# Slice attention in a ViT tower kernel: weighted sums with the tokens stationary, small products on both halves of the rows, and the next pair's normalising on ScalarE

## The chip, the cores and the metric

The kernel runs as one program on one core of one Trainium2 chip. The metric is the device time of one execution in microseconds. Shorthand of the profile: PE is TensorE (PEld its weight loads), DVE is VectorE, ACT is ScalarE, POOL is GpSimd, SP is SyncE. PSUM banks are called by their number, 0 to 7. "Step" below always means one step of the slice stage.

## What is computed

The input is 128 images of 3x224x224. A vision transformer of four layers makes 197 rows of 128 numbers of each, a class row is put before them (198 rows), and two residual blocks follow: a "slice" attention and a mixture of experts. The change lies in the slice attention alone, which is, for each image (N = 198 rows, 8 heads of width 64, M = 32 slices):

```
x_mid  = layernorm(h) @ Wx.T + bx          # per head, 64 wide
fx_mid = layernorm(h) @ Wfx.T + bfx
w      = softmax((x_mid @ Wslice.T + bslice) / temperature)     # N x 32 per head
norm   = sum of w over the N rows
token  = (fx_mid.T @ w).T / (norm + 1e-5)                       # 32 x 64 per head
q, k, v = token @ Wq.T, token @ Wk.T, token @ Wv.T
out_slice = softmax(q @ k.T * 64**-0.5) @ v
h += (w @ out_slice, heads side by side) @ Wout.T + bout
```

## The kernel before, in words

All images stay on the core in one buffer `H`, as two tiles of 99 rows for each image. The work goes by pairs of images (`NPAIR` = 64), so a pair has four tiles `t` of 99 rows. The program has four stages: embedding and tower (to about 5,297 us in the profiled execution), the tower's last normalising (to about 5,469 us), the slice stage (to about 6,357 us), and the experts.

In the slice stage every engine runs a function `slice_step(p, b)` of its own, 64 steps of it in the middle of a fill and a drain, two to a turn of a loop. Order on an engine is the order of the code; between engines there are only counters, each raised by the last instruction of a piece of work (`then_inc`) and waited for by number (`wait_ge`). A step works on several pairs at once: "first" functions on pairs p + 2 to p + 4, "second" on p + 1, "third" on p.

The steps of one pair, with the lines of PE's instruction in the kernel before:

- DVE `stats` (L731 to L741): mean and variance of the four tiles; POOL raises variance + epsilon to the power -1/2 (`rstd`, L538). DVE `first_b` (`norm_out`, L745) writes the normalised tiles `x1e`.
- PE `first_t` (L1916) turns them, ACT copies them to `yT`, PE `first_l` (L1923) makes the logits: four products of 256 columns. DVE `first_c` (L1101) adds the bias and takes them out of PSUM, `first_max` (L1107) takes the greatest, POOL subtracts it (L674), ACT takes the exponential (L1504), DVE sums (L1111) and inverts (L1114), POOL multiplies (L677): the weights `Lw`, 99 x 256 for each tile.
- PE `second_sums` (L1936): weights stationary, tokens moving (129 columns, the last is a one and gives `norm`). DVE `second_a` (L1120 to L1127) divides by `norm`: `Tp`. PE `second_sumsT` (L1953) turns `Tp`, ACT copies it to `TpT`. PE `second_tokens` (L1962) multiplies by Wfx; DVE `second_b` (L1136) adds the bias: `tok`. PE `second_tokensT` (L1971, four transposes), ACT copy `tokT`; PE `second_keys` (L1977, 64 rows, 512 columns, with `mqk`, the product of Wq and Wk), ACT copy `AT`; PE `second_values` (L1984, with `wvo`, Wv and Wout in one) and `second_scores` (L1992), both with 64 of the 128 rows. ACT copies the values to `Us`. DVE `second_c` adds the mask (L1143), takes the greatest (L1146) and scales it to a bias (L1148); ACT takes four exponentials (L1520).
- PE `second_weights` (L1946) turns `Lw`; ACT copies it to `wT`.
- PE `third_probs` (L2001) turns the exponentials, ACT copies them to `ET`, PE `third_values` (L2008), DVE `third_b` (L1158) divides: `Gs`; PE `third_out` (L2018, in two halves), DVE `third_c` (L1164) adds to `H`. POOL adds the row `bout` to `H` (L671).

On POOL a step is: L671, L674, L677, L538. On ACT: `ET`, `TpT`, `wT`, exponential of `Lw`, `tokT`, `AT`, `yT`, `Us`, four exponentials of `Sm`. The orders of PE and DVE stand with the change below.

## Time and profile before

| | us |
|---|---|
| median of 3 runs | 6617.59 |
| lowest and highest | 6613.19, 6618.93 |
| the profiled execution, its own time | 6617.78 |
| its span | 6616.0 |

| engine | busy us | share |
|---|---|---|
| PE | 6311.6 | 95% |
| DVE | 5387.1 | 81% |
| ACT | 4608.7 | 70% |
| POOL | 2313.9 | 35% |

The shares are means over four stages with different limits. In the slice stage the profile shows each group of matmuls of one function as one row; an fp32 matmul counts as two instructions, a transpose as one. A matmul's end is modelled, so the length of a group is best read from its start to the start of the next group.

### The profile page before, as it was taken

Reading aid. Unit: us, or ns where it says so; the run is one execution under the profiler, and the core shown is the slowest. Engines: PE = TensorE matmul, PEld = TensorE weight load, DVE = VectorE, ACT = ScalarE, POOL = GpSimd, SP = SyncE. Lnnn points to the kernel's source line nnn. Section 1 sums busy time; section 2 is a strip of 40 time slices with the busy share of each in tenths; the row PEclk is TensorE's granted clock in tenths of the full one; section 3 lists DMA queues with packets and bytes.
Section 4 is the critical chain, followed back from the end, with each engine's and each line's share of the span. In section 5 each row is a group of like instructions: output and inputs, shape, how many; then the busy total and the mean of one; then the engine's idle time right before and its main releaser. Section 6 shows DMA issues by size and latency. Waiting matters only on the chain.

```text
span 6616.0 us, 206953 instructions
## 1 busy us (share of the span) xinstructions
PE 6311.6 (95%) x61394; PEld 5060.5 (76%) x61394; DVE 5387.1 (81%) x17489; ACT 4608.7 (70%) x9664; POOL 2313.9 (35%) x2000
## 2 busy tenths in 40 slices
PE   8999999999999999999999999999999908999988
PEld 8977777777777777877777777777777806888855
DVE  2288888878888887788888878888887797888855
ACT  2277777777777777777777777777777764554564
POOL 0122222264222223622222255222223684444432
PEclk9999999999999999999999999999999958999989
DMA  8744444403444442044444402444442000000002
GB/s 253 245 134 128 130 131 127 114 3 88 131 128 130 128 131 56 11 135 131 127 131 128 125 3 80 128 131 128 131 129 62 0 13 0 0 0 0 0 17 64
DMA packets 561637, 617.05 MB, mean 93 GB/s; under 512 B 86548, under 2 KB 511632, under 8 KB 561488
## 3 DMA queue, kind: packets, MB, share of 16 engines
q1 hardware_dynamic: 561490, 615.28, 33.3%
q8 instruction: 69, 1.13, 0.1%
q14 instruction: 78, 0.64, 0.0%
HBM read 394.28 MB, written 220.60 MB: 93 GB/s over the span
## 4 chain that ended last, share of the span: by engine, by line
PE 92%; issue 3%; DVE 2%; POOL 1%; ACT 1%; POOLq 0%; DVEq 0%; ACTq 0%
PE ps L1683 14%; PE ps L1658 13%; PE ps L1698 13%; PE ps L1846 7%; PE ps L1837 5%; PE ps L1592 4%; PE ps L1724 4%; PE ps L1630 3%; PE ps L1739 3%; PE ps L1625 3%; PE ps L1623 3%; PE ps L2018 2%; PE ps L1923 2%; PE ps L1936 2%; PE ps L1671 1%
## 5 line engine op out<-in xcount | busy, mean ns | idle before, releaser
L1333 ACT ACTIVATE U<-ps 99x396 f32<-99x396 f32 x4096 | 1996.6, 501 | 748.0 <-PE ps L1683 698.0
L808 DVE TENSOR_REDUCE mx<-ps 99x2 f32<-99x394 f32 x4096 | 2206.6, 563 | 223.6 <-PE ps L1658 192.8
L1683 PE MATMUL ps<-QK 112*99 112x198 f32 x8192 | 1575.2, 284 | 10.5 <-ACT QK L1323 6.7
L1658 PE MATMUL ps<-QK 96*99 96x198 f32 x8192 | 1571.0, 284 | 4.9 <-DVE mx L808 4.6
L1658 PEld LDWEIGHTS ps<-QK 96*99 96x99 f32 x8192 | 1055.8, 167 | 327.7 <-issue 199.1
L544 POOL TENSOR_TENSOR arstd<-ave,half 99x4 f32<-99x4 f32 x256 | 260.8, 1019 | 2977.8 <-DVE ave L779 2977.8
L1683 PEld LDWEIGHTS ps<-QK 112*99 112x99 f32 x8192 | 1042.0, 166 | 300.2 <-issue 144.4
L1698 PE MATMUL ps<-U 99*32 99x198 f32 (+1 forms) x16384 | 957.7, 340 | 0.1
L538 POOL TENSOR_TENSOR rstd<-ve,half 99x4 f32<-99x4 f32 x448 | 461.3, 1030 | 581.9 <-DVE ve L741 397.8
L1698 PEld LDWEIGHTS ps<-U 99*32 99x32 f32 (+1 forms) x16384 | 390.9, 109 | 218.0 <-ACT U L1333 2.1
L1846 PE MATMUL ps<-w,U 128*99 128x128 f32 x4096 | 489.4, 273 | 0.0
L1846 PEld LDWEIGHTS ps<-w,U 128*99 128x99 f32 x4096 | 456.9, 166 | 1.2 <-issue 0.7
L1323 ACT ACTIVATE QK<-ps 32x792 fp32r<-32x792 f32 x512 | 422.1, 824 | 17.1 <-PE ps L1671 4.4
L1410 ACT ACTIVATE U<-ps,cols 128x396 f32<-128x396 f32 x512 | 300.5, 591 | 171.2 <-PE ps L1837 168.9
L1837 PE MATMUL ps<-yT,w 128*128 128x396 f32 x1024 | 393.4, 508 | 2.3 <-ACT yT L1402 2.3
L554 POOL TENSOR_TENSOR H<-H,fbrow 99x512 f32 (+1 forms) x256 | 326.8, 1277 | 104.6 <-ACT z L1418 100.7
L554 POOL TENSOR_TENSOR H<-H,pbrow 99x512 f32 (+1 forms) x256 | 327.0, 1278 | 48.4 <-POOL z L566 47.9
L1724 PE MATMUL ps<-ident,oraw 128*99 128x128 f32 x2048 | 327.4, 282 | 1.3 <-ACT oraw L1339 1.3
L758 DVE SCALAR_TENSOR_TENSOR parts<-ps,cols,parts 128x396 fp32r<-128x396 f32 x512 | 319.1, 624 | 6.4 <-issue 5.3
L1739 PE MATMUL ps<-wpj,onT 128*99 128x128 f32 x2048 | 309.2, 273 | 0.0
L911 DVE TENSOR_TENSOR H<-H,ps 99x512 f32 (+1 forms) x256 | 176.1, 688 | 155.3 <-PE ps L1846 155.3
L1592 PE MATMUL ps<-U,wc 128*128 128x196 f32 x1536 | 277.8, 331 | 19.4 <-POOL M L532 19.4
(190 smaller groups left out, 11413.6 us busy)
## 6 DMA issues: line engine op xcount, KB each, us to landing
parts_d<-parts SPq DMA_DIRECT2D x256, 792.0 KB, 3.3
QK<-parts_d SPq DMA_DIRECT2D x1536, 99.0 KB, 2.3
QK<-parts_d SPq DMA_DIRECT2D x3072, 49.5 KB, 2.1
U<-in_patches SPq DMA_DIRECT2D x128, 588.0 KB, 4.8
out_h<-H SPq DMA_DIRECT2D x128, 96.0 KB, 1.8
w<-in_fc_w SPq DMA_DIRECT2D x8, 128.0 KB
wqkv<-in_qkv_w SPq DMA_DIRECT2D x4, 192.0 KB
wc<-in_conv_w SPq DMA_DIRECT2D x1, 384.0 KB
```

The costliest lines, as they stand in the source:

```text
L538: nc.gpsimd.tensor_tensor(rstd[:, b, :], ve[:, b, :], half[:, :], ALU.pow).then_inc(s_pw, 1)
L554: nc.gpsimd.tensor_tensor(H[:, ds(p * 4, 4), :], H[:, ds(p * 4, 4), :], row[:, :].unsqueeze(1).to_broadcast([TT, 4, DIM]), ALU.add).then_i ...
L808: nc.vector.reduce_max(mx[:, qt, 2 * t:2 * t + 2], bank(S_BANK + u % 2, TT, W2).rearrange("p (e m) -> p e m", e=2)[:, :, 0:VT], AX.X).then ...
L1333: nc.scalar.activation(PT[:, v, :], bank(T_BANK + v % 2, TT, W2), ACT.Exp, scale=SCALE).then_inc(probs_ready, 1)
L1592: last = nc.tensor.matmul(bank(b % 2, 128, NPATCH), wc[:, c, :], patch[:, b, c, :], start=(c == 0), stop=(c == KCH - 1))
L1658: last = nc.tensor.matmul(ps[0:TT, S_BANK + u % 2, e * NT:(e + 1) * NT], QK[0:96, b, t, 0, jj * NT + qt * TT:jj * NT + (qt + 1) * TT], QK[ ...
L1683: last = nc.tensor.matmul(ps[0:TT, T_BANK + v % 2, e * NT:(e + 1) * NT], QK[0:112, sb_, t, 1 + e, sj * NT + kt * TT:sj * NT + (kt + 1) * T ...
L1698: last = nc.tensor.matmul(ps[32 * i:32 * i + 32, O_BANK, g * NT:(g + 1) * NT], Vx[0:K, vb, 2 * vj + kt, 4 * g + i, :], PT[0:K, 2 * w + i / ...
L1724: last = nc.tensor.transpose(ps[0:TT, R_BANK, (2 * qt + g) * DIM:(2 * qt + g + 1) * DIM], oraw[:, g * NT + qt * TT:g * NT + (qt + 1) * TT] ...
L1739: last = nc.tensor.matmul(ps[0:TT, R_BANK, qt * DIM:(qt + 1) * DIM], onT[:, qt * TT:(qt + 1) * TT], wpj[:, :], start=True, stop=True)
L1837: nc.tensor.matmul(bank(2 + c, 128, W2), w1[:, c * 128:(c + 1) * 128], yT[:, :], start=True, stop=True).then_inc(mlp_hidden, 1)
L1846: last = nc.tensor.matmul(ps[0:TT, 4 + 3 * b, t * DIM:(t + 1) * DIM], gT[:, b, c, t * TT:(t + 1) * TT], w2[:, c, :], start=(c == 0), stop= ...
```

## The change

It does the following in the slice stage, and prepares `mqk` and `wvo` on 128 rows (two copies of Wq and Wv are loaded for it, 16 loads in place of 14).

- `second_sums` has the tokens stationary and the weights moving: four products of 256 columns, which come out already turned. `second_sumsT`, its copy's source and DVE's `Tp` are gone; ACT copies the sums straight to `TpT`.
- `norm` comes from ACT: the copy `wT` is four instructions of 198 columns, each with an accumulated sum (`snorm`). DVE's `seps` now reads `snorm`, which lies in SBUF. The division moves behind the tokens: DVE writes `pre` and then `tok` with a further instruction.
- Two heads' tokens lie side by side on 128 rows: `second_tokensT` is two transposes, `tokT` and `AT` are 128 x 256, `second_keys` one product of 256 columns with a block-diagonal `mqk`, and `second_values` and `second_scores` run their products alternately on rows 0 to 63 and 64 to 127, into two banks. Scores go to banks 6 and 7 and come before the values.
- `mqk` carries -1/8, so that the scores come out negative and scaled; the mask is subtracted, the least taken, and `nmx` is gone.
- DVE's `norm_out` is replaced by a small instruction `sshift` (-mean times rstd) on DVE and four instructions on ACT.

```diff
-            def first_b(p, b):
-                dve.wait_ge(sl_normedT, START + p - 1)
-                dve.wait_ge(sl_sums, START + p - 1)
-                norm_out(p, b, x1e[:, b], sl_rstd, sl_normed)
+            def first_shift(p, b):
+                dve.wait_ge(sl_rstd, START + p + 1)
+                dve.wait_ge(sl_normed, START + p - 1)
+                nc.vector.scalar_tensor_tensor(out=sshift[:, b, :], in0=mv[:, b, :, 0], scalar=-1.0, in1=rstd[:, b, :],
+                                               op0=ALU.mult, op1=ALU.mult).then_inc(sl_shift, 1)
...
             def second_a(p):
-                dve.wait_ge(sl_sums, START + p + 1)
-                tv = ps[:, 3:5, 0:2 * (DIM + 1)].rearrange("p b (c n) -> p b c n", n=DIM + 1)
-                nc.vector.tensor_scalar(seps[:, :].rearrange("p (b c) -> p b c", b=2), tv[:, :, :, DIM], 1e-5, None,
-                                        ALU.add).then_inc(sl_norm_eps, 1)
+                dve.wait_ge(sl_weightsT_in, START + p + 1)
+                nc.vector.tensor_scalar(seps[:, :], snorm[:, :], 1e-5, None, ALU.add).then_inc(sl_norm_eps, 1)
                 dve.wait_ge(sl_norm_eps, START + p + 1)
                 nc.vector.reciprocal(srec[:, :], seps[:, :]).then_inc(sl_norm_inverted, 1)
+            def second_b(p):
+                dve.wait_ge(sl_tokens, START + p + 1)
+                for k in range(4):
+                    last = nc.vector.scalar_tensor_tensor(out=pre[:, k, :], in0=bfx[:, k % 2, :], scalar=snorm[:, k:k + 1],
+                                                          in1=ps[:, 4, k * SD:(k + 1) * SD], op0=ALU.mult, op1=ALU.add)
+                last.then_inc(sl_mean, 1)
+                dve.wait_ge(sl_mean, START + p + 1)
                 dve.wait_ge(sl_norm_inverted, START + p + 1)
-                dve.wait_ge(sl_meanT, START + p)
-                dve.wait_ge(sl_tokens_in, START + p)
-                nc.vector.tensor_tensor(Tp[:, :, :].rearrange("p (b c) n -> p b c n", b=2), tv,
-                                        srec[:, :].rearrange("p (b c) -> p b c", b=2).unsqueeze(3)
-                                        .to_broadcast([128, 2, 2, DIM + 1]), ALU.mult).then_inc(sl_mean, 1)
-            def second_b(p):
-                dve.wait_ge(sl_tokens, START + p + 1)
                 dve.wait_ge(sl_tokensT, START + p)
-                for k in range(4):
-                    last = nc.vector.scalar_tensor_tensor(out=tok[:, k, :], in0=bfx[:, k % 2, :], scalar=Tp[:, k, DIM:DIM + 1],
-                                                          in1=ps[:, 4, k * SD:(k + 1) * SD], op0=ALU.mult, op1=ALU.add)
-                last.then_inc(sl_tokens_in, 1)
+                nc.vector.tensor_tensor(tok[:, :, :], pre[:, :, :], srec[:, :].unsqueeze(2).to_broadcast([128, 4, SD]),
+                                        ALU.mult).then_inc(sl_tokens_in, 1)
             def second_c(p):
                 dve.wait_ge(sl_scores, START + p + 1)
                 dve.wait_ge(sl_probsT, START + p)
-                nc.vector.tensor_tensor(Sm[:, :, :], bank(4, 128, 512).rearrange("p (k n) -> p k n", k=4),
-                                        smask[:, :].unsqueeze(1).to_broadcast([128, 4, 128]), ALU.add).then_inc(sl_scores_masked, 1)
+                nc.vector.tensor_tensor(Sm[:, :, :].rearrange("p (j k) n -> p k j n", j=2),
+                                        ps[:, 6:8, 0:256].rearrange("p k (j n) -> p k j n", j=2),
+                                        smask[:, :].unsqueeze(1).unsqueeze(1).to_broadcast([128, 2, 2, 128]),
+                                        ALU.subtract).then_inc(sl_scores_masked, 1)
                 dve.wait_ge(sl_scores_masked, START + p + 1)
-                nc.vector.reduce_max(rmx[:, :], Sm[:, :, :], AX.X).then_inc(sl_score_max, 1)
-                dve.wait_ge(sl_score_max, START + p + 1)
-                nc.vector.tensor_scalar(nmx[:, :], rmx[:, :], -(float(SD) ** -0.5), None, ALU.mult).then_inc(sl_score_negmax, 1)
+                nc.vector.tensor_reduce(rmx[:, :], Sm[:, :, :], AX.X, ALU.min).then_inc(sl_score_min, 1)
...
+            def first_b(p, b):
+                act.wait_ge(sl_shift, START + p + 1)
+                act.wait_ge(sl_normedT, START + p - 1)
+                act.wait_ge(sl_sums, START + p - 1)
+                for t in range(4):
+                    last = nc.scalar.activation(x1e[:, b, t, 0:DIM], H[:, ds(p * 4 + t, 1), :].rearrange("p a d -> p (a d)"),
+                                                ACT.Identity, bias=sshift[:, b, t:t + 1], scale=rstd[:, b, t:t + 1])
+                last.then_inc(sl_normed, 1)
             def first_x(p):
                 act.wait_ge(sl_normedT, START + p + 1)
                 act.wait_ge(sl_logits, START + p)
                     act.wait_ge(sl_probsT, START + p + 1)
                     copy(ET[:, :], bank(5, 128, 512), sl_probsT_in)
                 if S:
-                    act.wait_ge(sl_meanT, START + q + 1)
+                    act.wait_ge(sl_sums, START + q + 1)
                     act.wait_ge(sl_tokens, START + q)
-                    copy(TpT[:, :], bank(3, 128, 512), sl_meanT_in)
+                    copy(TpT[:, :].rearrange("p (i n) -> p i n", i=2), ps[:, 3:5, 0:SL], sl_meanT_in)
                     act.wait_ge(sl_weightsT, START + q + 1)
                     act.wait_ge(sl_out, START + q - 1)
-                    copy(wT[:, 1 - b, :, :], ps[:, 6:8, 0:W2], sl_weightsT_in)
+                    act.wait_ge(sl_tokens_in, START + q)
+                    for k in range(4):
+                        last = nc.scalar.activation(wT[:, 1 - b, k % 2, k // 2 * NT:(k // 2 + 1) * NT],
+                                                    ps[:, 6 + k % 2, k // 2 * NT:(k // 2 + 1) * NT],
+                                                    ACT.Identity, accum_out=snorm[:, k:k + 1])
+                    last.then_inc(sl_weightsT_in, 1)
+                if Z:
+                    first_b(p + 3, 1 - b)
                 if F:
                     act.wait_ge(sl_shifted, START + p + 3)
                     nc.scalar.activation(Lw[:, b, :, :], Lw[:, b, :, :], ACT.Exp).then_inc(sl_exp, 1)
                 if S:
                     act.wait_ge(sl_tokensT, START + q + 1)
                     act.wait_ge(sl_scores, START + q)
-                    copy(tokT[:, :], bank(3, SD, 512), sl_tokensT_in)
+                    copy(tokT[:, :], bank(3, 128, 256), sl_tokensT_in)
                     act.wait_ge(sl_keys, START + q + 1)
-                    copy(AT[:, :], bank(4, SD, 512), sl_keys_in)
+                    copy(AT[:, :], bank(4, 128, 256), sl_keys_in)
                 if Z:
                     first_x(p + 3)
                 if S:
                     act.wait_ge(sl_values, START + q + 1)
                     act.wait_ge(sl_mixed, START + q)
-                    copy(Us[:, :, :], bank(3, 128, 512).rearrange("p (k n) -> p k n", k=4), sl_values_in)
-                    act.wait_ge(sl_score_negmax, START + q + 1)
+                    copy(Us[:, :, :].rearrange("p (j k) n -> p k j n", j=2), ps[:, 3:5, 0:256].rearrange("p k (j n) -> p k j n", j=2), sl_values_in)
+                    act.wait_ge(sl_score_min, START + q + 1)
                     act.wait_ge(sl_prob_sums_inverted, START + q)
                     for k in range(4):
-                        last = nc.scalar.activation(Sm[:, k, :], Sm[:, k, :], ACT.Exp, bias=nmx[:, k:k + 1],
-                                                    scale=float(SD) ** -0.5, accum_out=asum[:, k:k + 1])
+                        last = nc.scalar.activation(Sm[:, k, :], Sm[:, k, :], ACT.Exp, bias=rmx[:, k:k + 1],
+                                                    scale=-1.0, accum_out=asum[:, k:k + 1])
                     last.then_inc(sl_probs, 1)
...
                 for i in range(2):
-                    for c in range(2):
-                        for t in range(2):
-                            last = nc.tensor.matmul(ps[:, 3 + i, c * (DIM + 1):(c + 1) * (DIM + 1)],
-                                                    Lw[:, b, 2 * i + t, c * 128:(c + 1) * 128], x1e[:, b, 2 * i + t, :],
-                                                    start=(t == 0), stop=(t == 1))
+                    for t in range(2):
+                        last = nc.tensor.matmul(ps[:, 3 + i, 0:SL], x1e[:, b, 2 * i + t, 0:DIM], Lw[:, b, 2 * i + t, :],
+                                                start=(t == 0), stop=(t == 1))
                 last.then_inc(sl_sums, 1)
             def second_weights(p, b):
                 pe.wait_ge(sl_weightsT_in, START + p)
+                pe.wait_ge(sl_scores_masked, START + p)
                 for c in range(2):
                     for t in range(4):
                         last = nc.tensor.transpose(ps[:, 6 + c, t * TT:(t + 1) * TT], Lw[:, b, t, c * 128:(c + 1) * 128],
                                                    ident[0:TT, 0:TT])
                 last.then_inc(sl_weightsT, 1)
-            def second_sumsT(p):
-                pe.wait_ge(sl_mean, START + p + 1)
-                for k in range(4):
-                    last = nc.tensor.transpose(ps[:, 3, k * 128:(k + 1) * 128], Tp[:, k, 0:DIM], ident[:, :])
-                last.then_inc(sl_meanT, 1)
...
+            def of(k):
+                return slice(k % 2 * SD, (k % 2 + 1) * SD)
             def second_tokensT(p):
                 pe.wait_ge(init_done, 1)
                 pe.wait_ge(sl_tokens_in, START + p + 1)
-                for k in range(4):
-                    last = nc.tensor.transpose(ps[0:SD, 3, k * 128:(k + 1) * 128], tok[:, k, :], ident[:, :])
+                for j in range(2):
+                    last = nc.tensor.transpose(ps[:, 3, j * 128:(j + 1) * 128],
+                                               tok[:, 2 * j:2 * j + 2, :].rearrange("p k d -> p (k d)"), ident[:, :])
                 last.then_inc(sl_tokensT, 1)
             def second_keys(p):
                 pe.wait_ge(init_done, 1)
                 pe.wait_ge(sl_tokensT_in, START + p + 1)
-                nc.tensor.matmul(bank(4, SD, 512), mqk[:, :], tokT[:, :], start=True, stop=True).then_inc(sl_keys, 1)
+                nc.tensor.matmul(bank(4, 128, 256), mqk[:, :], tokT[:, :], start=True, stop=True).then_inc(sl_keys, 1)
             def second_values(p):
-                for k in range(4):
+                for j in range(2):
                     for i in range(4):
-                        h = 4 * (k % 2) + i
-                        last = nc.tensor.matmul(ps[32 * i:32 * i + 32, 3, k * DIM:(k + 1) * DIM],
-                                                tokT[:, k * 128 + 32 * i:k * 128 + 32 * i + 32],
-                                                wvo[:, h, :], start=True, stop=True)
+                        for k in (0, 1):
+                            last = nc.tensor.matmul(ps[32 * i:32 * i + 32, 3 + k, j * DIM:(j + 1) * DIM],
+                                                    tokT[of(k), j * 128 + 32 * i:j * 128 + 32 * i + 32],
+                                                    wvo[of(k), 4 * k + i, :], start=True, stop=True)
                 last.then_inc(sl_values, 1)
             def second_scores(p):
+                pe.wait_ge(sl_weightsT_in, START + p + 1)
                 pe.wait_ge(sl_keys_in, START + p + 1)
-                for k in range(4):
-                    last = nc.tensor.matmul(ps[:, 4, k * 128:(k + 1) * 128], AT[:, k * 128:(k + 1) * 128],
-                                            tokT[:, k * 128:(k + 1) * 128], start=True, stop=True)
+                for j in range(2):
+                    for k in (0, 1):
+                        last = nc.tensor.matmul(ps[:, 6 + k, j * 128:(j + 1) * 128], AT[of(k), j * 128:(j + 1) * 128],
+                                                tokT[of(k), j * 128:(j + 1) * 128], start=True, stop=True)
                 last.then_inc(sl_scores, 1)
```

PE, in the loop's steady step, before; `ps` is PSUM, the other names are the operands:

```order
L1923 MATMUL ps<-wcomb,yT 99x256 x4
L1936 MATMUL ps<-x1e,Lw 128x129 x8
L2001 MATMUL ps<-ident,Sm 128x128 x4
L1946 MATMUL ps<-ident,Lw 128x99 x8
L1953 MATMUL ps<-ident,Tp 128x128 x4
L2008 MATMUL ps<-Us,ET 128x128 x4
L1962 MATMUL ps<-wfxT,TpT 32x64 x16
L2018 MATMUL ps<-Gs,wT 99x128 x4
L1971 MATMUL ps<-ident,tok 64x128 x4
L2018 MATMUL ps<-Gs,wT 99x128 x4
L1977 MATMUL ps<-tokT,mqk 64x512
L1916 MATMUL ps<-ident,x1e 128x99 x4
```

After that come L1984 (x16) and L1992 (x4). The same step of PE in the changed kernel, from the sums on:

```order
L1953 MATMUL ps<-Lw,x1e 128x256 x4
L2018 MATMUL ps<-ident,Sm 128x128 x4
L1963 MATMUL ps<-ident,Lw 128x99 x8
L2025 MATMUL ps<-Us,ET 128x128 x4
L1973 MATMUL ps<-wfxT,TpT 32x64 x16
L2035 MATMUL ps<-Gs,wT 99x128 x4
L1985 MATMUL ps<-ident,tok 128x128 x2
L2035 MATMUL ps<-Gs,wT 99x128 x4
L1992 MATMUL ps<-tokT,mqk 128x256
L1934 MATMUL ps<-ident,x1e 128x99 x4
L2009 MATMUL ps<-tokT,AT 128x128 x4
L1999 MATMUL ps<-wo,tokT 32x128 x16
```

The transposes of the sums are gone, those of the tokens are two, and the scores (L2009) stand ahead of the values (L1999).

DVE, from the mask of one step to the tokens of the next, before:

```order
L1143 TENSOR_TENSOR Sm<-ps,smask 128x512
L1146 TENSOR_REDUCE rmx<-Sm 128x4
L1148 TENSOR_SCALAR nmx<-rmx 128x4
L1101 TENSOR_TENSOR Lw<-ps,bcomb 99x1024
L1120 TENSOR_SCALAR seps<-ps 128x4
L1123 RECIPROCAL srec<-seps 128x4
L1127 TENSOR_TENSOR Tp<-ps,srec 128x516
L1107 TENSOR_REDUCE gmx<-Lw 99x32
L1152 RECIPROCAL arec<-asum 128x4
L1158 TENSOR_TENSOR Gs<-ps,arec 128x512
L1136 SCALAR_TENSOR_TENSOR tok<-bfx,Tp,ps 128x64 x4
L745 TENSOR_SCALAR x1e<-H,mv,rstd 99x128 x4
```

The same stretch of DVE in the changed kernel, from the aggregates on:

```order
L738 BN_AGGR mv<-bnst 99x2 x4
L743 TENSOR_SCALAR ve<-mv 99x4
L1106 TENSOR_TENSOR Lw<-ps,bcomb 99x1024
L1098 SCALAR_TENSOR_TENSOR sshift<-mv,rstd 99x4
L1112 TENSOR_REDUCE gmx<-Lw 99x32
L1153 RECIPROCAL arec<-asum 128x4
L1159 TENSOR_TENSOR Gs<-ps,arec 128x512
L1124 TENSOR_SCALAR seps<-snorm 128x4
L1126 RECIPROCAL srec<-seps 128x4
L1132 SCALAR_TENSOR_TENSOR pre<-bfx,snorm,ps 128x64 x4
L1138 TENSOR_TENSOR tok<-pre,srec 128x256
L1116 TENSOR_REDUCE gsum<-Lw 99x32
```

`seps` and `srec` have moved from before the greatest (`gmx`) to behind `Gs`; the statistics (ending in `ve`) have moved from before the mask to between the mask and the next logits; `sshift` stands between the logits and `gmx`.

## Rows read from the trace of the kernel before

**Rows 1.** PE in one step, in order of time: start us, length us, engine, line, operation.

```profile
5784.10 1.97 PE L1923 MATMUL ps<-wcomb,yT 128*99 128x256 f32 x8
5785.91 1.96 PE L1936 MATMUL ps<-x1e,Lw 99*128 99x129 f32 x16
5787.70 0.60 PE L2001 MATMUL ps<-ident,Sm 128*128 128x128 f32 x4
...
5789.07 0.66 PE L1953 MATMUL ps<-ident,Tp 128*128 128x128 f32 x4
5789.56 1.06 PE L2008 MATMUL ps<-Us,ET 128*128 128x128 f32 x8
...
5791.46 1.12 PE L2018 MATMUL ps<-Gs,wT 128*99 128x128 f32 x8 [0.26 <-DVE Gs L1158]
5792.41 0.60 PE L1971 MATMUL ps<-ident,tok 128*64 128x128 f32 x4
5792.85 1.04 PE L2018 MATMUL ps<-Gs,wT 128*99 128x128 f32 x8
5793.85 1.04 PE L1977 MATMUL ps<-tokT,mqk 64*64 64x512 f32 x2
...
5795.31 1.08 PE L1984 MATMUL ps<-wo,tokT 64*32 64x128 f32 x32
5796.31 1.16 PE L1992 MATMUL ps<-tokT,AT 64*128 64x128 f32 x8
5797.40 0.46 PE L1923 MATMUL ps<-wcomb,yT 128*99 128x256 f32 x1
```

**Rows 2.** DVE in the same step, in order of time.

```profile
5784.21 0.69 DVE L1143 TENSOR_TENSOR Sm<-ps,smask 128x512 f32<-128x512 f32 x1 [0.73 <-PE ps L1992]
...
5786.11 1.22 DVE L1101 TENSOR_TENSOR Lw<-ps,bcomb 99x1024 f32<-99x1024 f32 x1 [0.26 <-PE ps L1923]
...
5790.71 0.69 DVE L1158 TENSOR_TENSOR Gs<-ps,arec 128x512 f32<-128x512 f32 x1 [0.49 <-DVE arec L1152]
5791.32 0.85 DVE L1136 SCALAR_TENSOR_TENSOR tok<-bfx,Tp,ps 128x64 f32<-128x64 f32 x4
...
5795.33 0.86 DVE L731 BATCH_NORM_STATS2 bnst<-H 99x6 f32 x4
...
5796.65 0.23 DVE L741 TENSOR_SCALAR ve<-mv 99x4 f32<-99x4 f32 x1
```

**Rows 3.** POOL around the same step, in order of time.

```profile
5794.94 1.91 POOL L677 TENSOR_TENSOR Lw<-Lw,grec 99x1024 f32<-99x1024 f32 x1 [2.81 <-DVE grec L1114]
5796.96 1.02 POOL L538 TENSOR_TENSOR rstd<-ve,half 99x4 f32<-99x4 f32 x1
5797.95 1.27 POOL L671 TENSOR_TENSOR H<-H,borow 99x512 f32 x1
```

**Rows 4.** The last normalising: POOL and DVE side by side, in order of time.

```profile
5459.87 1.18 POOL L648 TENSOR_TENSOR x1e<-x1e,wnorm 99x512 f32<-99x512 f32 x1
5459.94 1.13 DVE L1028 SCALAR_TENSOR_TENSOR fshift<-mv,rstd 99x4 f32<-99x4 f32 x1
```

**Rows 5.** DVE between the two steps of a turn of the loop.

```profile
5772.88 1.23 DVE L1101 TENSOR_TENSOR Lw<-ps,bcomb 99x1024 f32<-99x1024 f32 x1 [0.32 <-PE ps L1923]
```

**Rows 6.** DVE, the last instruction before the slice stage.

```profile
5468.83 0.42 DVE L1078 TENSOR_TENSOR bcomb<-bcomb,rtemp 99x256 f32<-99x256 f32 x1
```

**Rows 7.** ACT: a copy of keys in the slice stage.

```profile
5794.92 0.59 ACT L1487 ACTIVATE AT<-ps 64x512 f32<-64x512 f32 x1 [1.22 <-PE ps L1977]
```

**Rows 8.** ACT in the experts' stage: normalising on ACT, and a copy with a sum.

```profile
6440.88 1.65 ACT L1548 ACTIVATE x1e<-H,gshift,rstd 99x128 f32 x4 [1.92 <-DVE gshift L1221]
6442.43 0.31 ACT L1557 ACTIVATE zT<-ps 128x198 f32<-128x198 f32 x1
```

**Rows 9.** PE in the drain of the slice stage, in order of time.

```profile
6331.31 3.78 PE L1936 MATMUL ps<-x1e,Lw 99*128 99x129 f32 x16 [0.87 <-DVE Sm L1143]
```

**Rows 10.** The same stretch: us, each engine's busy time (instructions), clock granted to PE.

```profile
6331.00:6332.00 1.00, 0.69 (x3) 0.72 (x4) 0.93 (x3) 0.00 (x0) 0.00 (x0) 0.60 0.00 0
```

64 lines of the change are left out of this document (34 added, 30 removed).

## The prediction

> **What bounds the kernel now.** First I read the busy table and the chain that ended last: PE is busy 95% of the span and 92% of the chain is PE's. That is a mean over four stages, so I then read one step of the slice stage in order of time, engine by engine. A step runs from one L1923 to the next, 5784.10 to 5797.40, so 13.30 us [rows 1]. PE has something in flight nearly all of it, but not all of that is work: it waits for `Gs` before L2018 [rows 1], and small waits hide in the distances between starts. The reader is to see that PE's queue holds nearly everything, that DVE is next (81% over the span), and that nothing else is near.
>
> **What the change takes from PE.** By distances between starts [rows 1]: the turning of the sums (L1953 to L2008) 0.49 goes; the token transposes are two for four, half of 0.44 (L1971 to L2018), so 0.22; the keys have 256 columns for 512, half of the two passes, which took nearly all of 0.97 or 1.04: 0.43 by the columns; scores and values each issue as many products, and only if the two row halves run side by side does each lose half of its columns' time, again some 0.43 each. The four products of the new sums are like the four of L1923 in columns and rows, 1.81 against 1.79 for the sums of today: nothing. Together 2.0 us, and 13.3 - 2.0 = 11.3 us a step if every wait stayed as hidden as now.
>
> That row halves run side by side no row shows. The nearest is L1984: 16 products of 128 columns on four column quarters take 1.00 us (to L1992), no longer than the four products over all columns of L1992, 1.09 [rows 1]; quarters of the columns do overlap fourfold. So bounds for the scores are 0.66 and 1.09 us, and I take 0.66. The Trainium skill, "TensorE: Matmul & The Clock Gate", Part 3 (packing small matmuls), says that products on distinct row groups run concurrently; by it the sum is the same 0.66, and without it the step is longer by 0.43 (a rival below).
>
> **Which wait ends last then.** With PE shorter, the dependences decide, and here DVE's new order and POOL matter. Let V be the end of `ve`. From V one can go around:
>
> 1. POOL starts the power 0.08 after V (5796.88 to 5796.96) and adds the row to `H` (L671) from 0.99 later, for 1.27: until V + 2.34 [rows 2, 3].
> 2. DVE does the logits (1.22) [rows 2] and then `sshift`, which has two operands in SBUF. How such an instruction fares beside POOL the last normalising shows [rows 4]: `fshift` has the same form; it started 0.07 after POOL's L648 and ended at 5461.07, where POOL ended at 5461.05; it lasted 1.13 us. `ve`, with one SBUF source, did likewise: it ended at 5796.88, POOL's L677 at 5796.85 [rows 2, 3]. So `sshift` waits for the end of L671, V + 2.36, whenever it starts after it. The Trainium skill, "SBUF — State Buffer", section on the two separate sides of SBUF, says the same as a rule: an exclusive lock, kept for the whole instruction by whoever starts first. The trace agrees, by 1.13 us [rows 4].
> 3. The greatest, as many elements as the logits, so about 1.2: to M = V + 3.5. POOL then subtracts for 1.91 (L677 has that shape [rows 3]), to V + 5.5.
> 4. Meanwhile `Gs` ends by about V + 4.4. `seps`, which used to read PSUM, now has one source in SBUF, as `ve` has, and so it waits for POOL too: V + 5.5. This is the new wait that nothing in the listing of the change shows.
> 5. The reciprocal 0.2, four `pre` 0.85 like the four `tok` [rows 2], and `tok` itself, 128 x 256 with both operands in SBUF, 0.42 [rows 6] (POOL is idle then): V + 7.0.
> 6. PE: two transposes 0.22, half of `third_out` 0.95, with starts of 0.05 to 0.1: keys at V + 8.3 [rows 1].
> 7. Copy of the keys: it started 1.07 after L1977 [rows 1, 7], less 0.43 for the columns, and lasted 0.59 for 512 columns, for 256 about 0.38: V + 9.3. Scores at V + 9.5; the mask started 1.20 after L1992 (5784.21 is 13.30 before the next, and 5796.31 the start [rows 1, 2]), less 0.43: V + 10.2.
> 8. Mask 0.73, least 0.63 until the statistics start, statistics to `ve` 1.32 (5795.33 to 5796.65), `ve` at most 0.23 [rows 2]: 2.9. Next V: V + 13.1.
>
> So a step with both waits takes 13.1 us: of 2.0 gained on PE only 0.2 is left. Without the wait of `sshift`, M is at V + 2.5, POOL's subtraction ends at V + 4.4, when `Gs` is just done, so both waits vanish and about 1 us goes from the loop: 12.1 us.
>
> **Does `sshift` start ahead of L671?** DVE's next instruction starts up to 0.08 before the end of the last if it waits for nothing, so `sshift` starts at V - 0.08 + 1.22 - 0.08 = V + 1.06, and L671 starts at V + 1.07. It is on the edge. But this holds in one step of two alone: between the steps of two turns of the loop the logits came 0.32 after DVE's instruction before them [rows 5], and then `sshift` is at V + 1.46 and loses surely. I take one step lost and one won, 12.6 us in the mean, 0.70 less than 13.30. The fill and drain leave 62 full steps: 43 us. Around it: two memsets, two more small loads under the stage before, ACT in place of DVE in the fill, under 1 us together, and I take nothing.
>
> **ACT.** It gains four instructions of 99 x 128 in 1.65 us [rows 8] and has four copies of 198 columns, 0.31 each plus the reading of the sum [rows 8], for one of 792: about 2 us more a step for an engine busy 70% of the span, so it doesn't become the bound by its sum. By its order it could: its exponential of `Lw` starts when POOL's subtraction ends, V + 5.5, and takes, by the 0.59 for 512 columns [rows 7], at most 1.2: V + 6.7, and the transposed tokens are ready only at about V + 7.6. The normalising now stands ahead of that exponential, and it is not held up, since `sshift` is done at V + 2.4 at the latest. That cover is 0.9 us wide; what exceeds it goes on the loop. If the normalising were late, POOL's add of the row and the next transposes would wait for it; both come half a step later.
>
> The sum is against the profiled execution, 6617.78 us with a span of 6616.0, which is 0.2 above the median of the runs, 6617.59. 6617.6 - 43 = 6574.6, and I say 6574 us.
>
> **Rivals.**
>
> - Both waits in every step. `sshift` loses the edge, since POOL reads its operands as soon as it starts. For it: a lead of 0.07 was enough for POOL [rows 4]. Against it: here the two start together. 13.1 us a step, 62 x 0.2 = 12: 6605 us.
> - No wait: `sshift` always wins, or the lock is kept shorter. Then PE's own chain bounds: L1923 and sums 3.6, to third values 1.37 (L2001 to L2008 less 0.49), to `Gs` 1.15, `Gs` 0.69, `seps` to `tok` 1.5, and from the transposes through scores and values 3.7 [rows 1, 2]: 12.1 to 12.2 us, 62 x 1.15 = 71: 6547 us. Against it: the later logits of every second step [rows 5].
> - Row halves don't overlap: plus 0.43 in the loop, 13.03 us in the mean, 62 x 0.27 = 17: 6601 us.
> - All waits stay hidden, 11.3 us a step: 62 x 2.0 = 124, 6494 us. Little speaks for it, since steps 5 to 7 are a chain in any case.
> - Slower: PE's clock. At the stage's drain PE had been idle for 0.87 us after groups on 64 rows, and the clock then granted fell from 2.4 to 1.2 GHz (0.60 in the mean of that microsecond [rows 10]); the sums took 3.78 us for 1.96 [rows 1, 9]. In the step of 13.1 us PE stands between the first half of `third_out`, which ends at about V + 5.4, and the token transposes at V + 7.05, for 1.7 us; in the short one for 0.7. If gaps of that kind bring the lower clock into each pair of steps, sums and logits alone cost 3.6 us more per pair, of which at most the 1.0 to 1.9 us of PE's waits hide a part. Between 0 and +1.3 us a step over 12.6; I take 1.3, 13.9 us: 62 x 0.6 = 37 slower, 6655 us. It decides if the gap of 1.7 us is there and the work around it does not keep the clock up.
>
> **How the numbers follow.** Chances: forecast 0.38, both waits always 0.25, no wait 0.12, row halves 0.08, all hidden 0.03, clock 0.14. A measurement of this kernel can tell about 0.2%, 13 us. Both-waits (6605, 12 us off) is faster by that bound in 0.13 of its 0.25, row halves in 0.05 of 0.08, so faster 0.38 + 0.13 + 0.12 + 0.05 + 0.03 = 0.71, within 0.15, slower 0.14. The range reaches from the no-wait case with 7 us of room, 6540, past both-waits by an error of 0.35 us a step, 22 us: 6627. It leaves out the clock and the fully hidden case, 0.17.
>
> **What the profile after would show.** Right: steps alternating near 13.1 and 12.1 us; `sshift` of about 0.9 to 1.1 us in one step of two and 0.13 in the other, ending with POOL's add of the row; `seps` of up to 1 us, ending with POOL's subtraction, in the same steps; idle time of PE before the token transposes with DVE's `tok` as its releaser; scores taking 0.66 and values about 0.6 from start to start; PE's share of the stage near 85% at a granted clock of 1.00. Wrong: `seps` at 0.16 us beside POOL's subtraction, scores at 1.1, or a granted clock under 0.95 within the stage, or a wait of PE ended by ACT instead (the exponential of `Lw` late before `tokT`).

## The result, and the profile after

The changed kernel takes 6604.96 us (median of 11 runs, 6590.13 to 6610.70), the kernel before 6616.37 us beside it (11 runs, 6609.56 to 6622.35): ratio 0.9981, 95% interval 0.9972 to 0.9990. That is 11 us faster where 43 were forecast. The time lies in the range and the direction was right, but three quarters of the gain did not come. The profiled execution took 6610.70 us, the slowest of the 11, with a span of 6608.7 us and a mean granted clock of 0.970 (6616.0 us and 0.974 before).

One step of the loop on PE, from the changed kernel's trace in order of time (start us, length us, engine, line, operation, tiles, count, idle time before and its releaser), and behind it the next step's two places of interest. It is the counterpart of [rows 1].

```profile
5772.33 1.97 PE L1941 MATMUL ps<-wcomb,yT 128*99 128x256 f32 x8
5774.14 1.89 PE L1953 MATMUL ps<-Lw,x1e 99*128 99x256 f32 x8
5775.87 0.60 PE L2018 MATMUL ps<-ident,Sm 128*128 128x128 f32 x4
...
5779.16 1.12 PE L2035 MATMUL ps<-Gs,wT 128*99 128x128 f32 x8 [0.26 <-DVE Gs L1159]
5781.72 0.62 PE L1985 MATMUL ps<-ident,tok 128*128 128x128 f32 x2 [1.45 <-DVE tok L1138]
5782.13 1.91 PE L2035 MATMUL ps<-Gs,wT 128*99 128x128 f32 x8
5783.84 1.06 PE L1992 MATMUL ps<-tokT,mqk 128*128 128x256 f32 x2
...
5785.47 0.72 PE L2009 MATMUL ps<-tokT,AT 64*128 64x128 f32 x8
5786.11 0.67 PE L1999 MATMUL ps<-wo,tokT 64*32 64x128 f32 x32
5786.77 1.97 PE L1941 MATMUL ps<-wcomb,yT 128*99 128x256 f32 x8
...
5796.10 0.41 PE L1985 MATMUL ps<-ident,tok 128*128 128x128 f32 x2 [1.29 <-DVE tok L1138]
5796.34 1.04 PE L2035 MATMUL ps<-Gs,wT 128*99 128x128 f32 x8
5797.22 0.60 PE L1992 MATMUL ps<-tokT,mqk 128*128 128x256 f32 x2
5797.65 0.51 PE L1934 MATMUL ps<-ident,x1e 99*128 99x99 f32 x4
...
5799.62 0.68 PE L1941 MATMUL ps<-wcomb,yT 128*99 128x256 f32 x2
```

The work taken from PE is gone as forecast: the scores take 0.64 us from start to start (5785.47 to 5786.11) for 1.09, the keys 0.43 (5797.22 to 5797.65) for about 1, and four of the token transposes have become two. But PE now stands before the token transposes for 1.45 us in one step and 1.29 in the next, until DVE's `tok`. And the two steps differ: 14.44 us (5772.33 to 5786.77) and 12.85 us (to 5799.62), where the step of [rows 1] takes 13.30; over the loop before the steps alternate between 13.29 and 13.38. In the long one the second half of `third_out` (L2035) lasts 1.91 us for 1.04 and the keys 1.06 for 0.60. The view by stretches of the same microseconds says why (stretch, length, busy time of PE, PEld, DVE, ACT, POOL with instructions, granted clock as a share of 2.4 GHz, DMA):

```profile
5781.00:5782.00 1.00, 0.28 (x2) 0.31 (x3) 0.96 (x3) 0.32 (x1) 0.00 (x0) 0.89 0.00 0
5782.00:5783.00 1.00, 1.00 (x7) 1.00 (x6) 0.96 (x2) 0.38 (x1) 0.00 (x0) 0.50 0.00 0
...
5784.00:5785.00 1.00, 1.00 (x5) 0.71 (x4) 0.69 (x1) 0.06 (x1) 1.00 (x1) 0.50 0.00 0
5785.00:5786.00 1.00, 0.98 (x12) 0.80 (x10) 0.00 (x0) 0.82 (x2) 0.08 (x1) 0.90 0.00 0
```

After the idle time of 1.45 us, as the token transposes begin, the clock falls to 1.2 GHz (0.50); it is still there two microseconds later, and back at 2.4 GHz before the scores. Of the 61 distances from one group of token transposes to the next, behind the first two, 21 are longer by such a fall (14.25 to 14.39 us for about 12.92), all of them behind an idle time of 1.45 to 1.47 us; none follows the shorter idle times (1.17 to 1.31 us), and behind ten more of the long ones the distance stays short. What decides between these and the 21 stays open.

DVE in the same step, in order of time, the counterpart of [rows 2]:

```profile
5774.48 0.17 DVE L743 TENSOR_SCALAR ve<-mv 99x4 f32<-99x4 f32 x1
5774.59 1.22 DVE L1106 TENSOR_TENSOR Lw<-ps,bcomb 99x1024 f32<-99x1024 f32 x1
5775.78 1.23 DVE L1098 SCALAR_TENSOR_TENSOR sshift<-mv,rstd 99x4 f32<-99x4 f32 x1
5776.94 1.21 DVE L1112 TENSOR_REDUCE gmx<-Lw 99x32 f32<-99x1024 f32 x1
...
5779.02 1.14 DVE L1124 TENSOR_SCALAR seps<-snorm 128x4 f32<-128x4 f32 x1
...
5781.15 0.42 DVE L1138 TENSOR_TENSOR tok<-pre,srec 128x256 f32<-128x256 f32 x1
...
5790.54 0.84 DVE L1098 SCALAR_TENSOR_TENSOR sshift<-mv,rstd 99x4 f32<-99x4 f32 x1
```

And POOL, the counterpart of [rows 3]:

```profile
5774.73 1.02 POOL L540 TENSOR_TENSOR rstd<-ve,half 99x4 f32<-99x4 f32 x1 [2.56 <-DVE ve L743]
5775.72 1.27 POOL L673 TENSOR_TENSOR H<-H,borow 99x512 f32 x1
5778.22 1.91 POOL L676 TENSOR_TENSOR Lw<-Lw,gmx 99x1024 f32<-99x1024 f32 x1 [1.23 <-DVE gmx L1112]
...
5790.10 1.27 POOL L673 TENSOR_TENSOR H<-H,borow 99x512 f32 x1
```

`sshift` works on four columns and lasts 1.23 us: it ends at 5777.01, POOL's add of the row at 5776.99. `seps`, four columns too, lasts 1.14 and ends at 5780.16, POOL's subtraction at 5780.13. In the next step `sshift` starts 0.44 after the add and lasts 0.84. The groups of DVE's and PE's instructions from 5500 to 6200 us (busy us, mean ns of one, idle time before them) show that both waits stand in nearly every step:

```profile
L1124 DVE TENSOR_SCALAR seps<-snorm 128x4 f32<-128x4 f32 x53 | 55.7, 1050 | 0.0
L1098 DVE SCALAR_TENSOR_TENSOR sshift<-mv,rstd 99x4 f32<-99x4 f32 x53 | 54.6, 1030 | 0.0
L1985 PE MATMUL ps<-ident,tok 128*128 128x128 f32 x104 | 23.9, 317 | 70.5 <-DVE tok L1138 70.5
```

PE's 70.5 us of waiting over 52 steps are 1.36 us each. For the loop as a whole, the distance from the third to the last group of logits is 814.75 us before (5502.81 to 6317.56) and 817.50 us in this execution (5497.23 to 6314.73): the loop has gained nothing, it lost 2.8 us. The fill and the drain did gain. The slice stage is taken here from DVE's last instruction ahead of it ([rows 6], 5468.83) to its last addition to `H`, in the kernel before:

```profile
6357.26 0.69 DVE L1164 TENSOR_TENSOR H<-H,ps 99x512 f32<-99x512 f32 x1 [3.82 <-PE ps L2018]
```

and in the changed kernel:

```profile
5465.83 0.42 DVE L1083 TENSOR_TENSOR bcomb<-bcomb,rtemp 99x256 f32<-99x256 f32 x1
...
6348.45 0.69 DVE L1165 TENSOR_TENSOR H<-H,ps 99x512 f32<-99x512 f32 x1 [3.83 <-PE ps L2035]
```

From that first line to the third logits it is 33.98 us before and 31.40 after, from the last logits to the second line 39.70 and 33.72: 2.6 us and 6.0 us gained. With the loop the stage gained 5.8 us. The other 1.5 us of the 7.3 us of span lie outside it: the stage starts 3.0 us earlier, and what follows it takes 1.5 us longer. The kernels of the experiments, alike ahead of the stage, reach the same instruction at 5462.8 to 5473.7 us, so the change has no claim on these.

### The profile page after: what moved, and what is told of

Same layout as the page of the kernel before. It is cut to its first block, busy times and chain, and to the rows that moved or that the text cites. A ratio compares the mean times of both kernels' runs of the same rounds, so it can differ in the third digit from the quotient of the medians.

```text
span 6608.7 us, 205862 instructions
## 1 busy us (share of the span) xinstructions
PE 6212.2 (94%) x60498; PEld 4981.3 (75%) x60498; DVE 5391.2 (82%) x17236; ACT 4703.9 (71%) x10368; POOL 2311.2 (35%) x2000
## 4 chain that ended last, share of the span: by engine, by line
PE 90%; DVE 4%; issue 3%; ACT 1%; POOL 1%; SPq 0%; DMA 0%; POOLq 0%; DVEq 0%; ACTq 0%
PE ps L1701 14%; PE ps L1676 13%; PE ps L1716 13%; PE ps L1864 7%; PE ps L1855 5%; PE ps L1610 4%; PE ps L1742 4%; PE ps L1648 3%; PE ps L1757 3%; PE ps L1643 3%; PE ps L1641 3%; PE ps L1941 2%; PE ps L1953 2%; PE ps L1689 1%; PE ps L1750 1%
```

## The experiments

Each kernel was timed four times beside the kernel before. The times expected for the first three were too high, for a reason that the filled kernel shows below.

**One wait or both.** In the first, `sshift` moves behind the greatest on DVE, where POOL's add of the row is over:

```
                 if F:
                     first_c(p + 2, b)
-                if Z:
-                    first_shift(p + 3, 1 - b)
                 if F:
                     first_max(p + 2, b)
+                if Z:
+                    first_shift(p + 3, 1 - b)
```

> The changed kernel with one edit: on DVE the small instruction sshift stands behind the greatest (gmx), not ahead of it. Theory A (DVE's sshift, released by POOL's power, always meets POOL's add of the row, and seps meets POOL's subtraction, because both engines want the same way into SBUF): sshift takes 0.13 to 0.25 us in place of 1.05, the greatest and POOL's subtraction come about 1.0 us earlier, seps then waits 0 to 0.2 us in place of 1.04, a step takes 12.0 to 12.3 us without a fall of the clock (now 12.85 and 12.98), and the kernel about 6555 to 6570 us. Theory B (the time goes to PE's clock alone, DVE's waits are hidden by something else): sshift short, but steps of 12.9 and 14.4 as now, about 6603 us. Theory C (ScalarE's exponential behind its normalising is what holds the tokens): steps not shorter than 12.8, with PE's wait ended by ACT.

Measured: 6530.61 us (6529.05 to 6543.27), ratio 0.9872 [0.9856, 0.9889], steps of 12.00 and 12.30 us. The steps and `sshift` are as expected, `seps` (0.29 us) waits a little more, and the time is 24 us under the lower end of the expectation.

The second leaves `sshift` alone and moves `seps` and the reciprocal behind the four `pre`:

```
             def second_a(p):
                 dve.wait_ge(sl_weightsT_in, START + p + 1)
-                nc.vector.tensor_scalar(seps...)
-                nc.vector.reciprocal(srec...)
             def second_b(p):
                 for k in range(4): ... pre ...
                 last.then_inc(sl_mean, 1)
+                nc.vector.tensor_scalar(seps...)
+                nc.vector.reciprocal(srec...)
```

> The changed kernel with one edit: on DVE seps and its reciprocal stand behind the four instructions pre, just ahead of tok. Theory A: sshift still waits, 1.05 us; seps starts 0.8 us later and waits that much less, 0.2 to 0.4 us in place of 1.04; tok is ready 0.8 us earlier in the step, the step takes 12.1 to 12.3 us without a fall of the clock, the kernel about 6560 to 6575 us. Theory B: steps as now, about 6603 us. Theory C: as now.

Measured: 6540.60 us (6538.68 to 6544.82), ratio 0.9887 [0.9871, 0.9904], steps of 12.17 and 12.30: again as expected in its steps, and 19 us under the lower end in its time. The third has both edits:

> The changed kernel with both edits: sshift behind the greatest, seps and its reciprocal behind pre. Theory A: neither waits for POOL, and PE's own chain is then the bound; it should not be much shorter than with one edit, 11.9 to 12.2 us a step, the kernel about 6550 to 6565 us. If DVE's waits were independent and added up, it would be 11.1 us and about 6500 us. Theory B: about 6603 us.

Measured: 6524.71 us (6523.19 to 6531.90), ratio 0.9867 [0.9850, 0.9883], steps of 12.10 us, 25 us under the lower end of the expected time. By its median this is the fastest kernel here, 80 us below the changed one.

The two groups in the kernel with `sshift` moved:

```profile
L1124 DVE TENSOR_SCALAR seps<-snorm 128x4 f32<-128x4 f32 x57 | 16.7, 293 | 0.0
L1098 DVE SCALAR_TENSOR_TENSOR sshift<-mv,rstd 99x4 f32<-99x4 f32 x57 | 8.7, 153 | 0.0
```

In the kernel with `seps` moved:

```profile
L1098 DVE SCALAR_TENSOR_TENSOR sshift<-mv,rstd 99x4 f32<-99x4 f32 x57 | 58.4, 1025 | 0.0
L1132 DVE TENSOR_SCALAR seps<-snorm 128x4 f32<-128x4 f32 x57 | 16.4, 288 | 0.0
```

In the kernel with both, with PE's wait for `tok`:

```profile
L1985 PE MATMUL ps<-ident,tok 128*128 128x128 f32 x116 | 23.7, 286 | 32.5 <-DVE tok L1138 32.5
L1132 DVE TENSOR_SCALAR seps<-snorm 128x4 f32<-128x4 f32 x58 | 9.5, 164 | 0.0
```

The two waits are one chain and not two costs: taking away the first (1.03 to 0.15 us) shortens the second as well (1.05 to 0.29), since POOL's subtraction then starts and ends earlier; taking away the second alone leaves the first at its full length (1.03) and yet gains most of it, so `sshift` cost its time mainly through `seps`. The gains of 74 and 64 us give 80 together, not 139. Part of that is PE's clock, which either edit alone rescues (next experiment); without it the gains are 47 and 37 us, and 53 together. PE's wait for `tok` falls from 1.36 us a step to 0.56 (32.5 over 58).

**The lost clock.** The changed kernel gets one product of 128 x 128 x 512 just ahead of the token transposes, in PE's idle time; its result is written to a free bank and nobody reads it. No wait is changed.

```
+            def filler():
+                nc.tensor.matmul(bank(3, 128, 512), ident[:, :], we[:, 0:4, :].rearrange("p e n -> p (e n)"),
+                                 start=True, stop=True)
...
                 if S:
+                    filler()
                     second_tokensT(p + 1)
```

> The changed kernel with one edit: one product of 128x128 by 512 columns, whose result nobody reads, on PE ahead of the transposes of the tokens, where PE now stands idle for 1.3 to 1.45 us. Theory A with the clock as a second cost: the clock granted in the stage stays at 1.00, the steps of 14.4 us are gone, all take 12.85 to 13.0, and the kernel takes about 6586 to 6592 us, while sshift and seps wait as now (1.05 and 1.04 us). Rival (the long steps come from the waits and the lower clock only accompanies them): the steps of 14.4 us stay or become longer by the 0.9 us of the added product, 6605 to 6640 us.

Measured: 6577.90 us (6574.94 to 6582.11), ratio 0.9944 [0.9928, 0.9961]. A kernel with one more product on PE in each step is 27 us faster than the same without it. PE and its clock in the filled kernel, in order of time:

```profile
5777.05 1.02 PE L1982 MATMUL ps<-we,ident 128*128 128x512 f32 x2
5778.68 0.41 PE L1989 MATMUL ps<-ident,tok 128*128 128x128 f32 x2 [0.60 <-DVE tok L1138]
5778.92 1.04 PE L2039 MATMUL ps<-Gs,wT 128*99 128x128 f32 x8
```

The filler takes 1.02 us of the idle time, 0.60 is left, and the second half of `third_out` takes 1.04. Over each 100 us from 5500 to 6300 the granted clock is 1.00, where the changed kernel has 1.00 in the first and 0.93 to 0.97 in the others; here both, from the view by stretches, first the changed kernel:

```profile
5800.00:5900.00 100.00, 87.44 (x945) 72.75 (x944) 82.60 (x202) 60.19 (x198) 44.37 (x30) 0.93 0.00 0
```

and the filled one:

```profile
5800.00:5900.00 100.00, 91.59 (x1051) 72.00 (x1052) 87.05 (x208) 64.46 (x210) 46.48 (x30) 1.00 0.00 0
```

Its steps are 12.85 and 12.99 us throughout, with `sshift` (1.03) and `seps` (1.05) as long as before. So the clock's part is told from the waits' part: from the third to the last logits the filled kernel takes 788.62 us (5497.47 to 6286.09), 26 less than the kernel before and 29 less than the changed one. The 26 us are what the change gives with both waits in it; the 29 are what the clock took back in the profiled execution. The time is 8 us under the lower end that I had given: I had put the clock at 13 to 19 us of the changed kernel's median, and it is 27.

The same 27 us account for the times of the first three experiments. In all three the granted clock is 1.00 in each 100 us from 5600 to 6200, where PE's longest idle time before the token transposes in the loop is 0.78 us, and their expected times had counted the shorter steps alone. With 27 us taken off, the expected ranges are 6528 to 6543, 6533 to 6548 and 6523 to 6538 us, and each measured time lies in its own. Measured from the filled kernel, where both waits stand and the clock holds, the edits are worth 47, 37 and 53 us.

The cross test puts the same filler into the kernel with both edits, where PE's idle time is only 0.56 us and the clock is 1.00 anyway:

> The kernel with both edits (6524.7 us), and the added product of e4 ahead of the token transposes. If the clock is no cost there (the granted clock is 1.00 in the stage without it), the product can only fill the 0.5 us of idle time and push the transposes: it takes about 0.85 us, so steps of 12.3 to 12.5 us and 6537 to 6550 us. If the clock still costs something in that kernel, it is not slower than 6525 us.

Measured: 6535.33 us (6534.72 to 6535.79), ratio 0.9881 [0.9864, 0.9897], steps of 12.20 and 12.23. There the filler gains nothing: it costs 0.1 us a step, and the median is 11 us higher. That is less than I had put down (12.3 to 12.5 us a step), since most of the product fits into the wait. It is no cure by itself; it pays only where the clock would fall.

**Is it POOL's add of the row?** The rival was that `sshift` is slow for its place behind the power, whatever POOL does next. In this kernel POOL adds only the first of the 128 columns of `bout` to `H` (127 columns of the output bias are left out); order and waits are those of the changed kernel.

```
-                nc.gpsimd.tensor_tensor(H[:, ds(f * 4, 4), :], H[:, ds(f * 4, 4), :],
-                                        borow[:, :]...to_broadcast([TT, 4, DIM]), ALU.add)
+                nc.gpsimd.tensor_tensor(H[:, ds(f * 4, 4), 0:1], H[:, ds(f * 4, 4), 0:1],
+                                        borow[:, 0:1]...to_broadcast([TT, 4, 1]), ALU.add)
```

> The changed kernel, with POOL adding only the first column of the row bout to H, so that its instruction is short; 127 of the 128 columns of bout are left out of the output. DVE's order is untouched. Theory A (sshift is held by POOL's add of the row, for as long as that lasts, and seps by POOL's subtraction): sshift takes 0.15 to 0.3 us in place of 1.05, seps 0.2 to 0.5 in place of 1.04, the step 12.0 to 12.3 us, the kernel about 6530 to 6545 us, like the kernel with sshift moved. Rival (sshift is held by POOL's power or by some cost of its place behind the logits): sshift stays at 0.8 to 1.2 us and the kernel at about 6603 us.

Measured: 6526.76 us (6520.24 to 6533.92), ratio 0.9865 [0.9848, 0.9881], steps of 11.99 and 12.21: 3 us under the lower end of the expected time. The two groups:

```profile
L1124 DVE TENSOR_SCALAR seps<-snorm 128x4 f32<-128x4 f32 x57 | 14.2, 250 | 0.0
L1098 DVE SCALAR_TENSOR_TENSOR sshift<-mv,rstd 99x4 f32<-99x4 f32 x58 | 9.1, 157 | 0.0
```

With POOL's add at 0.20 us instead of 1.27, `sshift` lasts 0.157 at its old place. So neither the instruction nor its place behind the power costs the microsecond; the add of the row does. The rival falls.

**Row halves.** I had said that the scores are short because products on rows 0 to 63 and 64 to 127 run side by side. This kernel has both edits and issues the products of the lower half first and then those of the upper one, instead of in turn:

```
-                for j in range(2):
-                    for k in (0, 1):
+                for k in (0, 1):
+                    for j in range(2):
                         last = nc.tensor.matmul(ps[:, 6 + k, j * 128:(j + 1) * 128], AT[of(k), ...
```

> The kernel with both edits (6524.7 us, steps of 12.10), and the products of scores and values in another order: all of rows 0 to 63 first, then all of rows 64 to 127, in place of alternating. Theory A (the two row halves run side by side only where neighbours in the queue lie on different halves): scores take about 1.1 us from start to start in place of 0.65 and values about 0.9 to 1.0 in place of 0.59, both on PE's chain, the step 12.8 to 12.95 us, the kernel about 6567 to 6578 us. Rival (the scores are short for another reason, such as 256 columns in all or a half array costing half by itself): steps stay at 12.1 and the kernel at about 6525 us.

Measured: 6529.88 us (6522.28 to 6535.42), ratio 0.9875 [0.9859, 0.9892], steps of 12.11 and 12.14. My theory was wrong here: the scores take 0.65 us in that order too (5789.60 to 5790.25), and the time is within the spread of the kernel with both edits (6523.19 to 6531.90).

```profile
5789.60 0.72 PE L2009 MATMUL ps<-tokT,AT 64*128 64x128 f32 x8 [0.22 <-ACT AT L1497]
5790.25 0.69 PE L1999 MATMUL ps<-wo,tokT 64*32 64x128 f32 x32
```

That left two readings open, that the halves overlap in either order or that the scores are short for another reason (two banks). The last kernel tells these apart: again both edits and the order in turn, but all products of scores and values take rows 0 to 63, so the odd heads' part is left out. The cut below shows the scores; the values have `of(0)` for `of(k)` likewise.

```
-                        last = nc.tensor.matmul(ps[:, 6 + k, ...], AT[of(k), ...], tokT[of(k), ...])
+                        last = nc.tensor.matmul(ps[:, 6 + k, ...], AT[of(0), ...], tokT[of(0), ...])
```

> The kernel with both edits (sshift behind the greatest, seps behind pre), in which all products of the scores and of the values take rows 0 to 63: those of the odd heads then use the even heads' keys, queries and rows of wvo, so the odd heads' part is left out. Theory (the two row halves run side by side, in either order of issue): without the second half nothing overlaps, scores go back to the 1.09 us from start to start that four such products took before the change, values to 1.00; 0.44 us of that lie in the loop and 0.34 behind it on PE: 12.5 to 12.9 us a step for 12.1, 6550 to 6575 us. Rival (the scores are short because their four products go to two banks, or because of what stands around them, and not because of the rows): scores stay at 0.65 and values at 0.66, steps at 12.1, 6522 to 6532 us.

Measured: 6585.57 us (6578.47 to 6590.20), ratio 0.9958 [0.9942, 0.9975], steps of 12.90 and 12.97. PE in that kernel:

```profile
5779.47 1.13 PE L2009 MATMUL ps<-tokT,AT 64*128 64x128 f32 x8 [0.22 <-ACT AT L1497]
5780.53 1.11 PE L1999 MATMUL ps<-wo,tokT 64*32 64x128 f32 x32
5781.57 1.97 PE L1941 MATMUL ps<-wcomb,yT 128*99 128x256 f32 x8
```

beside the kernel with both edits, in its own step:

```profile
5784.55 0.71 PE L2009 MATMUL ps<-tokT,AT 64*128 64x128 f32 x8 [0.22 <-ACT AT L1497]
5785.19 0.67 PE L1999 MATMUL ps<-wo,tokT 64*32 64x128 f32 x32
5785.85 1.97 PE L1941 MATMUL ps<-wcomb,yT 128*99 128x256 f32 x8
```

On one half the scores take 1.06 us from start to start and the values 1.04, on two 0.64 and 0.66 (5785.19 to 5785.85), with the same banks, counts and order. So the rows are the reason, and the halves do run side by side. It cost 0.83 us a step, about the whole of both groups (0.42 + 0.38), so both lie in the loop there. I had expected a step of 12.5 to 12.9 us with 0.44 of the loss in the loop and 0.34 behind it; the time is 11 us above the upper end. Of the 58 us between the profiled executions of the two kernels 52 lie ahead of the last logits and 6 behind them. Why the order of issue makes no difference stays open; no run looked inside a group.

## Why the prediction was off, step by step

**PE's gain, 2.0 us a step: right.** The groups have the lengths that it gave, the keys 0.43, the scores 0.64, the values 0.66 for "some 0.6", and the new sums 1.73 for 1.79. The bound of 1.09 for scores that don't overlap was real too: 1.06 in the last experiment. The rule of the Trainium skill ("TensorE: Matmul & The Clock Gate", Part 3, on packing small matmuls) that products on distinct row groups run concurrently agrees with both numbers.

**The loop from V to V with both waits: right, 0.2 us too long at its end.** V is again the end of `ve`. Forecast against [rows 2, 3] of the changed kernel, V = 5774.65: the row added until V + 2.34 (5776.99: + 2.34), `sshift` to V + 2.36 (+ 2.36), the greatest to + 3.5 (+ 3.50), POOL's subtraction to + 5.5 (+ 5.48), `seps` to the same (+ 5.51), `tok` to + 7.0 (+ 6.92), 13.1 us in all, measured 12.85 to 12.99 where the clock holds. The loop without waits was put at 12.1 to 12.2; with both taken out it is 12.10. (The terms that the prediction gives for it add up to 12.0, not 12.1 to 12.2.) That a running POOL instruction holds one of four columns on DVE until it ends was the premise of both waits. For `sshift` the run with the short add shows it; for `seps` it rests on the ends that coincide (5780.16 and 5780.13) and on the fall from 1.05 to 0.16 us in the kernel with both edits, where it starts after the subtraction is over. It agrees with the Trainium skill, "SBUF — State Buffer", section on the two separate sides of SBUF (an exclusive lock on the shared port pair for the whole instruction), by 1.23 us for `sshift` here against 0.15 without the overlap.

**The failed step: "Does `sshift` start ahead of L671?"** I took DVE's queue alone for the start of `sshift`, V + 1.06, found POOL's add at V + 1.07, called it the edge, and forecast one step lost and one won. But `sshift` reads `rstd`, which POOL's power writes, and the power is POOL's instruction just ahead of the add. It ends at 5775.75, V + 1.10; the add has begun at 5775.72, and `sshift` begins at 5775.78. So here an instruction that waits for the result of one POOL instruction finds the next one already running, since that one has nothing left to wait for. It is so throughout: in 62 of the 64 steps `sshift` starts 0.05 to 0.95 us after an add has begun, and the two others lie in the fill. The row for it was there: the power was in step 1 of my own loop (5796.96, 1.02 long, the add at 5797.95 [rows 3]), but I used it only for POOL's times and not for its reader. How much the reading alone decides is not shown: by DVE's queue alone `sshift` would have started at about 5775.73, a tie with the add, and no run takes the reading away. The rival "both waits in every step", which had 0.25, is what happens. Its own price was a little too dear: 12.92 us a step for 13.1, against 13.3 to 13.4 before, so 26 us gained in the loop for 12.

**The second failed step, and the larger one in size: the clock as a rival beside the waits instead of a term on top of them.** The sum of the forecast holds nothing for the clock, and 29 us were lost to it; the first failed step took 17 of the 43 us (26 for 43). The rival said that it decides if the idle time of 1.7 us before the token transposes is there, and that is the idle time that both waits make. So its chance hung on theirs, and I had spread them as if one excluded the other, and priced the case with both waits, and the 13.1 us steps of the forecast itself, as if the clock held. The place was right, the size was not: it was priced at 1.3 us in every step on top of 12.6, and it came in 21 steps of 61, with 1.4 us each (14.44 for 12.98), 30 us in sum, which agrees with the 29 us that the filler gave back. It may also be why the runs of the changed kernel spread over 20 us (6590 to 6611, mean granted clock 0.975 to 0.970), if the number of steps that lose the clock differs. That is not shown: only the profiled execution can be counted step by step, and kernels whose clock holds through the loop spread over up to 14 us too (6529.05 to 6543.27 with `sshift` moved).

**Fill and drain: taken as nothing, worth 8.6 us.** The fill to the third logits is 2.6 us shorter and the drain behind the last ones 6.0. A likely reason, not tested, is that a pair's own chain is exposed there, and it has become shorter.

**ACT: right.** Its norming and its copies with a sum have about the lengths given (1.67 and 0.34 to 0.37 us), and the transposed tokens come after its exponential of `Lw`: it ended at 5781.32, the tokens' transposes began at 5781.72. The cover, 0.9 us by the forecast, is the idle time ahead of ACT's copy of the tokens, 1.06 us in this step, in which the transposes ran at the lower clock, and about 0.8 where the clock held:

```profile
5778.71 1.67 ACT L1487 ACTIVATE x1e<-H,sshift,rstd 99x128 f32 x4
5780.25 1.07 ACT L1521 ACTIVATE Lw<-Lw 99x1024 f32<-99x1024 f32 x1
5782.38 0.38 ACT L1497 ACTIVATE tokT<-ps 128x256 f32<-128x256 f32 x1 [1.06 <-PE ps L1985]
```

The whole account, for the profiled execution: 26.1 us from the loop with both waits and 8.6 from fill and drain are gained, 28.9 are taken back by the clock, and 1.5 lie outside the stage: 7.3 us of span.

## What to carry to other kernels

A tiny instruction on DVE that reads two SBUF operands, or one in a form like `seps`, can wait for the whole rest of the POOL instruction beside it (1.23 us for 0.15, 1.14 for 0.16), so place it by what POOL does at that moment; and if it reads POOL's result, check whether POOL's next instruction has already begun. When a forecast opens an idle time on PE, ask in the same breath what the clock does behind it, and add that cost to the case instead of listing it beside it. Two small moves in DVE's order were worth 80 us here, 27 of them through the clock: seven times what the whole change was worth without them.

## What the runs showed of the hardware that I had not expected

- The granted clock fell to 1.2 GHz after idle times of PE as short as 1.45 us, and in a rhythm: in every second step over long stretches (14.44, 12.85, 14.44, ...), and not at all in others with the same idle times. One product of 1.02 us in the idle time kept it at 2.4 GHz.
- Four products on the two row halves take 0.64 to 0.65 us whether they are issued in turn or half after half; on one half they take 1.06.
